# A spin mixer with a top-2 expert layer: one register load a group, bias rows by tile, and the fifth superblock's fields moved behind the experts

## The chip, the cores and the metric

The kernel runs on one core of one Trainium2 chip. The metric is the device time of one execution in microseconds (us); for the kernel before it is the median of three runs.

## The reference

What is computed, for x of 2 batches of 2048 tokens with 128 features; the result is the sum of x, the mixer and the expert layer, both fed with the normalised x:

```python
xn = _layernorm(x, axis=-1)
s = jnp.einsum('bni,oi->bno', xn, W_spin) + b_spin
mean_field = jnp.mean(s, axis=1, keepdims=True)
global_influence = jnp.einsum('bmd,od->bmo', mean_field, W_global)
energy_fields = jnp.einsum('bnd,od->bno', s, W_J)
scores = jnp.einsum('bnd,bmd->bnm', energy_fields, s) / jnp.sqrt(128.0)
local_field = jnp.einsum('bnm,bmd->bnd', softmax(scores), s)
mixer = jnp.tanh(beta * (s + global_influence + local_field))

top_vals, top_idx = jax.lax.top_k(xt @ Wg.T + bg, 2)        # 16 experts
rw = jax.nn.softmax(top_vals)
gu = jnp.einsum('th,ehf->tef', xt, Wgu) + bgu[None]
gate, up = jnp.minimum(gu[..., ::2], 7.0), jnp.clip(gu[..., 1::2], -7.0, 7.0)
out_e = jnp.einsum('tef,efh->teh', (up + 1.0) * gate * sigmoid(gate * 1.702), Wd) + bd[None]
experts = jnp.einsum('teh,te->th', out_e, cw)               # cw: rw on the two chosen experts
result = x + mixer + experts
```

## The kernel before

There is no scheduler: each engine has its own program, written in order, and semaphores with counts join them. Tables in the code (`s_order`, `e_order`, `ROUTE_AT`, `ADD_X_AT`, `field_at`) fix at which step which engine does what.

**Prologue.** SyncE (SP) loads x and the weights (L245 to 323, in an order by hand). VectorE and ScalarE normalise x in eight chunks (`moments`, `deviation`, `normalise`, the last at L733), TensorE turns the tokens so that features lie on partitions, and the weights are folded. ScalarE then loads the function table for the exponential (L795).

**Mixer.** The work goes in eight superblocks k of 512 queries, each against 16 tiles of 128 keys of its batch: 128 steps i = 16k + j. In a step TensorE makes the 128x512 scores as three products of fp32r halves (helper `three`, L457 to 459: high by high, high by low, low by high), ScalarE takes the exponential (L800) and copies the high half (L809), VectorE makes the low half (L942), and TensorE adds the values two steps later into a bank O. Ahead of each superblock the row maxima of some scores are taken (L511 on TensorE, L957 on VectorE), turned (L518) and copied by ScalarE as the shift of the exponent (L814). At the end of a superblock the sum is split into two halves, oTh by ScalarE (`values_hi`, L820) and oTl by VectorE (`values_lo`, L981). `fields` on TensorE (L605 to 607) multiplies them by the folded matrix with the global row in it, AEh and AEl, six fp32r products a call, two calls a superblock (steps 24 + 16k and 26 + 16k). `combine` on VectorE divides by the denominator and adds s (L987, L990), `squash` on ScalarE takes the tanh (L832). `global_in` on VectorE makes the global row of each batch as two halves (L974 to 977). The plain fp32 product of L591 makes it on TensorE.

**Routing.** VectorE and GpSimd choose two experts a token in 13 pieces at steps 10 to 29 and give each token a place in an array of 80 tiles of 128 slots, ordered by expert. Pieces 11 and 12 (L1101, L1103) make on one partition a table of 80 experts, written twice in `eid`: times the width of the weights and times that of the bias. GpSimd then scatters the tokens into the slots in DRAM by 64 indirect DMAs (L418).

**Experts.** They stand between steps 79 and 80 (`MOE_AT` is 80). 20 groups of four slot tiles pass; those in the middle are hardware loops on TensorE (L700), VectorE and SP with two groups an iteration. For a group TensorE turns the slots (L556), multiplies by gate and up of each tile's expert (12 products of 256 columns, `gate_up`), turns the gated product of the group before (L659) and multiplies by the down weights of the group two before (`down`): for each of four tiles one product of 128 columns that adds the bias (L667, ones by a matrix `wbd` with the two halves of the bias of each expert on two partitions and zeros elsewhere) and three of 128 columns. VectorE copies gate and up from PSUM (L1185, L1186), GpSimd multiplies (L437), VectorE finishes the gate (L1191) and makes low halves (L1115); ScalarE makes high halves (L826, L872), the gate's tanh (L878) and the scaled copy of the result (L885). SP loads the rows (L298) and stores the results (L302). The columns of weights are chosen by registers, loaded by L644 from `eid`: four of the group, four of two groups before and four of their bias:

```python
def expert_step(g, u, rows=True, results=True):
    columns = experts_of(g, 0, TOP_W)
    if results:
        down_w, down_b = experts_of(g - 2, 0, TOP_W), experts_of(g - 2, 1, TOP_B)
```

Before the first of these, TensorE makes `gate_up(0)` and the fields of superblock 4, which share a bank with the turned slots: `pe.wait_ge(e_free, e_no["F", 4, 1] + 1)` holds the turns of group 1 until both are combined. After the experts the steps 80 to 127 go on, while GpSimd gathers the results by 64 indirect DMAs (L448) and they are added and stored.

## Time and profile before

| | us |
|---|---|
| runs | 494.46, 499.33, 494.79 |
| median | 494.79 |
| the profiled execution | 493.05 |
| its span (first to last instruction) | 491.3 |
| busy in it: TensorE, VectorE, ScalarE, GpSimd | 368.9, 304.2, 254.2, 212.5 |

The profiled execution is a run of its own; its span is what the rows of the trace are counted in, from 0 to 491.3. Names of engines in rows: PE is TensorE (PEld its weight loads, PEldq and PEq its queues), DVE VectorE, ACT ScalarE, POOL GpSimd, SPq the DMA starts of SP. In brackets stands the idle time of the engine just before, and what ended it. The ends of products are modelled, and products overlap in the pipeline: the distance of starts tells what one costs.

### The profile page before, as it was taken

How to read it: one execution, taken by the hardware profiler on the slowest of the kernel's cores; microseconds unless marked ns; L12 is line 12 of the kernel's file. 1: busy time of each engine (PE TensorE's matmuls, PEld its weight loads, DVE VectorE, ACT ScalarE, POOL GpSimd, SP SyncE). 2: the span in 40 equal slices, each digit the busy share in tenths (PEclk: the TensorE clock that was granted, in tenths of full speed). 3: DMA queues.
4: the chain of work that ended last, by engine and by line, in shares of the span. 5: the costliest groups of instructions: out<-in, count | busy, mean ns of one | idle time of the engine just before them, and what ended most of it. 6: DMA issues, size and time to landing. Idle time of an engine off the chain costs nothing.

```text
span 491.3 us, 6386 instructions
## 1 busy us (share of the span) xinstructions
PE 368.9 (75%) x1910; PEld 302.0 (61%) x1912; DVE 304.2 (62%) x602; ACT 254.2 (52%) x517; POOL 212.5 (43%) x245
## 2 busy tenths in 40 slices
PE   2776998799516731799997899899988199397592
PEld 2564885577305520588886899899976076275472
DVE  4976779997315410596975776676675159174273
ACT  5756665556214210667772556656664156165371
POOL 5457922157776776000001433333327566517330
PEclk9877999999766965799997999999999789679596
DMA  6994000001110211000202243443232122105121
GB/s 169 352 375 174 0 1 1 23 17 49 55 53 16 75 51 50 1 22 0 66 3 62 65 128 103 111 129 107 63 93 62 43 65 63 44 28 113 31 43 44
DMA packets 36874, 36.24 MB, mean 74 GB/s; under 512 B 3600, under 2 KB 28656, under 8 KB 36848
## 3 DMA queue, kind: packets, MB, share of 16 engines
q1 hardware_dynamic: 32752, 27.53, 18.3%
q0 software_dynamic: 4096, 8.40, 6.4%
q8 instruction: 12, 0.20, 0.2%
q14 instruction: 14, 0.11, 0.1%
HBM read 19.10 MB, written 16.78 MB: 73 GB/s over the span
## 4 chain that ended last, share of the span: by engine, by line
PE 51%; DVE 20%; issue 14%; another core or an unknown queue 7%; ACT 5%; SPq 1%; DMA 1%; POOL 1%; DVEq 0%; ACTq 0%
PE PS L457 13%; PE PS L459 12%; PE PS L458 12%; PE PS L511 6%; DVE mx L957 5%; DVE pl L942 4%; PE PS L556 2%; PE PS L659 1%; PE PS L667 1%; ACT xy L885 1%; DVE gu_sb L1185 1%; DVE pl L1115 1%; ACT xn L733 1%; DVE stats L925 1%
## 5 line engine op out<-in xcount | busy, mean ns | idle before, releaser
L800 ACT ACTIVATE PS<-PS 128x512 f32<-128x512 f32 x128 | 74.7, 584 | 141.7 <-remote 64.1
L942 DVE TENSOR_TENSOR pl<-PS,ph 128x512 fp32r<-128x512 f32 x128 | 87.8, 686 | 64.7 <-issue 33.5
L957 DVE TENSOR_REDUCE mx<-PS 128x1 f32<-128x512 f32 x128 | 84.6, 683 | 57.4 <-PE PS L511 20.4
L809 ACT ACTIVATE ph<-PS 128x512 fp32r<-128x512 f32 x128 | 76.6, 598 | 12.1 <-ACT PS L800 0.4
L511 PE MATMUL PS<-xT,gq 128*128 128x512 f32 x128 | 53.1, 453 | 38.2 <-DVE mx L957 28.4
L457 PE MATMUL PS<-gq,xT 128*128 128x512 f32 x128 | 56.0, 437 | 26.3 <-DVE pl L942 12.6
L457 PE MATMUL PS<-ph,rows 128*128 128x512 f32 x128 | 55.1, 430 | 23.1 <-DVE pl L942 18.9
L418 POOL DMA_INDIRECT slots_x<-xn,posu x64 | 62.9, 983 | 19.8 <-issue 18.9
L511 PEld LDWEIGHTS PS<-xT,gq 128*128 128x128 f32 x128 | 25.9, 205 | 51.4 <-DVE mx L957 34.9
L458 PE MATMUL PS<-gq,xT 128*128 128x512 f32 x128 | 52.9, 413 | 0.0
L459 PE MATMUL PS<-gq,xT 128*128 128x512 f32 x128 | 52.9, 413 | 0.0
L458 PE MATMUL PS<-pl,rows 128*128 128x512 f32 x128 | 52.8, 412 | 0.0
L459 PE MATMUL PS<-ph,rows 128*128 128x512 f32 x128 | 52.4, 409 | 0.0
L437 POOL TENSOR_TENSOR gu_sb<-gu_sb 128x512 f32<-128x512 f32 x20 | 25.5, 1276 | 60.5 <-DVE gu_sb L1186 60.5
L448 POOL DMA_INDIRECT gy<-slots_y,posu x32 | 30.8, 962 | 38.8 <-DVE made L1125 30.6
L457 PEld LDWEIGHTS PS<-gq,xT 128*128 128x128 f32 x128 | 25.9, 203 | 34.5 <-issue 16.2
L457 PE MATMUL PS<-wh,ph 128*128 x160 | 46.9, 293 | 0.0
L457 PEld LDWEIGHTS PS<-ph,rows 128*128 128x128 f32 x128 | 25.5, 199 | 33.1 <-DVE pl L942 24.5
L458 PE MATMUL PS<-wl,ph 128*128 x160 | 45.1, 282 | 0.0
L459 PE MATMUL PS<-wh,pl 128*128 x160 | 45.0, 282 | 0.0
L448 POOL DMA_INDIRECT made<-slots_y,posu x32 | 30.6, 957 | 20.2 <-DMA slots_y<-xy 10.7
L1115 DVE TENSOR_TENSOR pl<-PS,ph 128x512 fp32r<-128x512 f32 x40 | 27.4, 686 | 9.7 <-ACT ph L826 8.8
(183 smaller groups left out, 727.5 us busy)
## 6 DMA issues: line engine op xcount, KB each, us to landing
slots_x<-xs SPq DMA_DIRECT2D x1, 5120.0 KB, 21.8
xy<-slots_x SPq DMA_DIRECT2D x20, 256.0 KB, 2.9
slots_y<-xy SPq DMA_DIRECT2D x20, 256.0 KB, 2.4
xn<-in_L_attn_x SPq DMA_DIRECT2D x8, 256.0 KB, 4.2
w_f<-in_L_ffn_Wgu SPq DMA_DIRECT2D x1, 2048.0 KB, 12.1
late<-in_L_ffn_Wgu SPq DMA_DIRECT2D x1, 2048.0 KB, 17.7
xs<-in_L_attn_x SPq DMA_DIRECT2D x8, 256.0 KB, 3.1
out_y<-made SPq DMA_DIRECT2D x8, 256.0 KB, 2.4
```

The costliest lines, as they stand in the source:

```text
L418: pool.indirect_dma_start(slots_x, bass.IndirectOffsetOnAxis(ap=posu[:, c, t:t + 1], axis=0), xn[:, t], None).then_inc(scat[c], 16)
L437: g.tensor_tensor(gu_sb[:, u, 1], gu_sb[:, u, 1], gu_sb[:, u, 0], ALU.mult).then_inc(au_ready, 1)
L448: pool.indirect_dma_start((made[:, k % 6], gy[:, k % 2])[c][:, t], None, slots_y, bass.IndirectOffsetOnAxis(ap=posu[:, c, 4 * k + t:4 * k ...
L457: mm(o, ah, bh, start=start, stop=False)
L458: mm(o, ah, bl, start=False, stop=False)
L459: return mm(o, al, bh, start=False, stop=stop)
L511: mm(o, gq[:, k % 3, 0, a * P:(a + 1) * P], xT[k // CB][:, 0, 512 * c:512 * c + 512], start=True, stop=True).then_inc(mx_fill, 1)
L800: A(S[:, n % 3], S[:, n % 3], ACT.Exp).then_inc(exp_done, 1)
L809: A(ph[:, i % RING], S[:, n % 3], ACT.Copy).then_inc(s_hi, 1)
L942: v.tensor_tensor(dst, S[:, n % 3], high.bitcast(F32), ALU.subtract).then_inc(s_lo, 1)
L957: v.tensor_reduce(mx4[:, a, c:c + 1], MX[:, n % 2], AX.X, ALU.max).then_inc(mx_free, 1)
L1115: v.tensor_tensor(pair[1], tiles4(T[:, bank]), pair[0].bitcast(F32), ALU.subtract).then_inc(t_lo, 1)
```

## The change

It has five parts.

1. One register load of eight a group. The table is made on 80 partitions (a comparison and a sum of 80 x 15), written to DRAM and read back twice, shifted by two groups, as `cols_of`; the bias's columns are no longer needed.
2. The bias. Its halves go to DRAM as rows; GpSimd gathers 80 of them by the table (one indirect DMA, after the first 32 scatters), SP writes them out by tile (`b_slots`) and loads for each group 512 columns on two partitions (`wb`). TensorE adds them by one product of 512 columns. `wbd` and its memset on GpSimd go.
3. The fields of superblock 4 move from the experts' entry to steps 88 and 90, with combine, tanh (step 92) and the addition of x (step 83 to 94).
4. The fields are two plain fp32 products a call, of one oT and one AE; `values_lo` and the low halves AEl go.
5. In the prologue the table load moves ahead of ScalarE's last spin copies, and `normalise(7)` behind the first shift row; TensorE makes 4, 6 and 4 products into an unused bank ahead of its waits (`idle_products`).

```diff
-                sp.dma_start(wbd[0:1].bitcast(F32), bd_hl[0].bitcast(F32)).then_inc(wbd_in, 16)
-                sp.dma_start(wbd[1:2].bitcast(F32), bd_hl[1].bitcast(F32)).then_inc(wbd_in, 16)
+                sp.dma_start(b_d.rearrange("e (s n) -> e s n", s=2), b_rows[0:NE].bitcast(F32)).then_inc(bd_kept, 16)
...
+                sp.dma_start(eid_d, eid[0:NSLOT_TILES]).then_inc(eid_kept, 16)
+                for at in range(2):
+                    sp.dma_start(cols_of[:, 2 * at:NG + 2 * at, 4 * at:4 * at + 4], four).then_inc(cols_in, 16)
...
+                def bias_in(g, u):
+                    if not (isinstance(g, int) and g < 2):
+                        sp.wait_ge(y_done, g - 1)
+                    sp.dma_start(wb[:, u].bitcast(F32), b_slots[:, bass.ds(512 * g, 512)]).then_inc(b_in[u], 16)
...
                     rows_in(2 * j + 1, 1)
                     results_out(2 * j, 0)
+                    bias_in(2 * j, 0)
                     rows_in(2 * j + 2, 0)
                     results_out(2 * j + 1, 1)
+                    bias_in(2 * j + 1, 1)
...
+                    pool.wait_ge(eid_ready, 1)
+                    pool.wait_ge(bd_kept, 16)
+                    pool.indirect_dma_start(b_rows[:].rearrange("t s n -> t (s n)").bitcast(F32), None, b_d,
+                                            bass.IndirectOffsetOnAxis(ap=eid_u[0:NSLOT_TILES], axis=0)).then_inc(b_found, 16)
...
+            def idle_products(n):
+
+                for _ in range(n):
+                    mm(O[:, 1], Hh[:], xT[0][:, 0, 0:512], start=True, stop=True)
...
-                    mm(o[:, a * w:(a + 1) * w], oTh[:, q], AEh[:, b], start=True, stop=False)
-                    mm(o[:, a * w:(a + 1) * w], oTl[:, q], AEh[:, b], start=False, stop=False)
-                    m = mm(o[:, a * w:a * w + D], oTh[:, q], AEl[:, b], start=False, stop=True)
+                    m = mm(o[:, a * w:(a + 1) * w], oT[:, q], AE[:, b], start=True, stop=True)
...
-            def down(u, at_w, at_b):
+            def down(g, u, columns):
                 gh, gl = gatedT[u]
+                pe.wait_ge(b_in[u], b_uses(g, u))
+                mm(O[:, u], onesr[0:2], wb[:, u], start=True, stop=False)
                 for a in range(4):
-                    cols = bass.ds(at_w[a] + F2, D)
-                    o = O[:, u, a * P:(a + 1) * P]
-                    mm(o, onesr[:], wbd2[:, bass.ds(at_b[a], D)], start=True, stop=False)
-                    m = three(o, gh[:, a], gl[:, a], wh2[:, cols], wl2[:, cols], start=False)
+                    cols = bass.ds(columns[a] + F2, D)
+                    m = three(O[:, u, a * P:(a + 1) * P], gh[:, a], gl[:, a], wh2[:, cols], wl2[:, cols], start=False, stop=a == 3)
...
             gate_up(0, columns)
-            fields(4, 0)
-            fields(4, 1)
-            pe.wait_ge(e_free, e_no["F", 4, 1] + 1)
+            pe.wait_ge(e_free, e_no["F", 3, 1] + 1)
...
-            def values_lo(k):
-                dve.wait_ge(o_hi, k + 1)
-                v.tensor_tensor(oTl[:], O[:, k % 2], oTh[:].bitcast(F32), ALU.subtract).then_inc(o_lo, 1)
...
-                    link(v.tensor_tensor(at_or_after, bc(iot[0:1, :], size, 2), bc(ends[0:1, 0:NE - 1], size, 1), ALU.is_ge))
+                    link(v.tensor_tensor(small[0:NSLOT_TILES, 3, 0:NE - 1], pidx[0:NSLOT_TILES].broadcast_to([NSLOT_TILES, NE - 1]),
+                                         ends[0:NSLOT_TILES, 0:NE - 1], ALU.is_ge))
...
-            ADD_X_AT = {40: 0, 54: 1, 66: 2, 78: 3, 83: 4, 110: 5, 126: 6}
+            ADD_X_AT = {40: 0, 54: 1, 66: 2, 78: 3, 94: 4, 110: 5, 126: 6}
```

In the order of instructions, TensorE's program at the loop's head, before (`eid` is the table of experts, L700 the loop, L556 the turns of slots; REGISTER_ALU and ISA rows are its registers' work):

```order
L700 UNCONDITIONAL_BRANCH
L700 ISA
L644 TENSOR_LOAD eid
L644 ISA
L644 TENSOR_LOAD eid
L644 ISA
L644 TENSOR_LOAD eid
L677 ISA
L554 REGISTER_ALU [waits t_lo]
L556 MATMUL PS<-ident,xy 128x128 [waits ones_in]
```

The same place in the changed kernel, where the loop is L734, the load L681 and the turns L594:

```order
L734 UNCONDITIONAL_BRANCH
L734 ISA
L681 TENSOR_LOAD cols_of
L714 ISA
L592 REGISTER_ALU [waits t_lo]
L594 MATMUL PS<-ident,xy 128x128 [waits ones_in]
```

Two of the three loads ahead of the turns are gone, and the one left reads `cols_of`.

TensorE's program at the experts' entry, before: the second of the two fields calls behind `gate_up(0)` (L605 to 607; the first reads the same, with the same waits) and the first load of the next group:

```order
L605 MATMUL PS<-AEh,oTh 128x130 [waits grow_ready,o_lo,e_free]
L606 MATMUL PS<-AEh,oTl 128x130
L607 MATMUL PS<-AEl,oTh 128x128
L605 MATMUL PS<-AEh,oTh 128x130
L606 MATMUL PS<-AEh,oTl 128x130
L607 MATMUL PS<-AEl,oTh 128x128
L644 TENSOR_LOAD eid [waits e_free]
```

And in the changed kernel, from the last products of `gate_up(0)` (L487 to 489) to the turns of group 1's slots (L594):

```order
L487 MATMUL PS<-wh,ph 128x256
L488 REGISTER_ALU
L488 MATMUL PS<-wl,ph 128x256
L489 MATMUL PS<-wh,pl 128x256
L681 TENSOR_LOAD cols_of [waits e_free]
L594 MATMUL PS<-ident,xy 128x128 [waits ones_in,t_lo]
L594 MATMUL PS<-ident,xy 128x128 x3
```

The twelve products of the fields have left the place; the wait on e_free that stays is for superblock 3's combines.

ScalarE's program at the end of the prologue, before (L750 copies spins, L733 normalises, L795 loads the table, L814 copies the shift row, L800 is the first exponential):

```order
L750 ACTIVATE sl<-PS 128x288 [waits e_fill] x2
L733 ACTIVATE xn<-xn,shift,rstd 128x127 [waits rstd_ready]
L733 ACTIVATE xn<-xn,shift,rstd 128x127 x3
L795 ACT_TABLE_LOAD
L795 ACTIVATE warm<-epsc 128x1
L814 ACTIVATE gq<-PS 1x512 [waits mx_fill]
L800 ACTIVATE PS<-PS 128x512 [waits s_fill]
```

In the changed kernel (the same lines are L784, L767, L819, L847 and L833; the table load stands eight rows higher, behind `deviation(7)`):

```order
L784 ACTIVATE sl<-PS 128x288 [waits e_fill] x2
L847 ACTIVATE gq<-PS 1x512 [waits mx_fill]
L767 ACTIVATE xn<-xn,shift,rstd 128x127 [waits rstd_ready]
L767 ACTIVATE xn<-xn,shift,rstd 128x127 x3
L833 ACTIVATE PS<-PS 128x512 [waits s_fill]
```

The shift row now stands directly behind the spins, the last normalisation between it and the first exponential.

## Rows read from the trace of the kernel before

**Rows 1.** Stretches: length, busy (count) PE, PEld, DVE, ACT, POOL; PEclk, DMA, GB/s.
```profile
43.28:104.60 61.32, 54.92 (x261) 42.70 (x261) 52.47 (x101) 37.89 (x72) 28.39 (x16) 0.98 0.03 9
124.60:154.40 29.80, 10.51 (x28) 7.37 (x27) 6.88 (x11) 6.44 (x12) 21.89 (x25) 0.62 0.12 40
199.75:260.32 60.57, 59.99 (x277) 48.75 (x275) 49.77 (x89) 44.46 (x78) 0.88 (x6) 0.97 0.08 24
260.32:285.49 25.17, 20.97 (x153) 20.07 (x153) 16.34 (x29) 10.84 (x23) 7.30 (x13) 0.86 0.25 69
285.49:345.19 59.70, 54.78 (x468) 53.65 (x469) 41.90 (x65) 36.70 (x92) 20.47 (x40) 1.00 0.40 110
```

**Rows 2.** Timeline, expert loop: start, us, engine, line, what, [idle before].
```profile
308.93 0.65 PE L556 MATMUL PS<-ident,xy 128*128 128x128 f32 x4 [0.79 <-DVE pl L1115]
...
311.04 0.69 DVE L1185 TENSOR_SCALAR gu_sb<-PS 128x512 f32<-128x512 f32 x1
...
313.07 0.65 PE L556 MATMUL PS<-ident,xy 128*128 128x128 f32 x4
...
314.54 0.39 SPq L302 DMA_DIRECT2D slots_y<-xy  x1
...
314.88 0.69 DVE L1115 TENSOR_TENSOR pl<-PS,ph 128x512 fp32r<-128x512 f32 x1 [0.40 <-ACT ph L826]
...
315.36 0.31 PE L667 MATMUL PS<-wbd,onesr 128*128 x1
...
315.49 0.68 DVE L1185 TENSOR_SCALAR gu_sb<-PS 128x512 f32<-128x512 f32 x1
...
318.13 0.32 PE L556 MATMUL PS<-ident,xy 128*128 128x128 f32 x1 [0.80 <-DVE pl L1115]
```

**Rows 3.** Line 644, register loads: count, ns min/median/max, first and last start.
```profile
L644 PEldq TENSOR_LOAD <-eid x60: 327/331/517, 259.4 to 355.1; - x60
```

**Rows 4.** Order of time at the loop's entry.
```profile
261.85 0.30 PE L605 MATMUL PS<-AEh,oTh 128*128 128x130 f32 x1
...
263.42 1.26 POOL L437 TENSOR_TENSOR gu_sb<-gu_sb 128x512 f32<-128x512 f32 x1 [3.87 <-DVE gu_sb L1186]
...
266.00 0.68 DVE L1191 SCALAR_TENSOR_TENSOR gu_sb<-th,gu_sb 128x512 f32<-128x512 f32 x1
...
266.62 1.09 PE L556 MATMUL PS<-ident,xy 128*128 128x128 f32 x4 [1.40 <-DVE sl L990]
```

**Rows 5.** Order of time, the plain fp32 product of line 591.
```profile
71.15 0.38 PE L591 MATMUL PS<-Cg,wglT 128*128 128x128 f32 x2
```

**Rows 6.** VectorE by line and form: busy us, mean ns; idle before.
```profile
L981 DVE TENSOR_TENSOR oTl<-PS,oTh 128x512 fp32r<-128x512 f32 x8 | 5.5, 683 | 2.8 <-ACT oTh L820 2.8
...
L1101 DVE TENSOR_TENSOR late<-iot,ends 1x1200 f32<-1x1200 int32 x1 | 1.4, 1385 | 0.0
...
L977 DVE TENSOR_TENSOR AEl<-grow,AEh 1x128 fp32r<-1x128 f32 x2 | 0.6, 280 | 0.1
```

**Rows 7.** Order of time at the end, a product of the last fields call.
```profile
484.17 0.41 PE L606 MATMUL PS<-AEh,oTl 128*128 128x130 f32 x1
```

**Rows 8.** Order of time in the prologue, up to the first score.
```profile
37.86 1.63 ACT L733 ACTIVATE xn<-xn,shift,rstd 128x127 f32<-128x127 f32 x4
...
38.01 0.63 PE L518 MATMUL PS<-ident,nmz 128*128 128x128 f32 x4 [0.49 <-DVE nmz L962]
39.51 1.28 ACT L795 ACT_TABLE_LOAD   x1
...
41.63 0.77 PE L457 MATMUL PS<-gq,xT 128*128 128x512 f32 x1 [2.99 <-ACT gq L814]
...
42.19 0.63 PE L458 MATMUL PS<-gq,xT 128*128 128x512 f32 x1
```

**Rows 9.** DMA issues: count, KB each, median us from issue to landing.
```profile
wbd<-oTl SPq DMA_DIRECT2D x1, 8.0 KB, 3.8
```

**Rows 10.** Order of time on ScalarE under GpSimd's first run of indirect DMAs.
```profile
142.31 0.58 ACT L800 ACTIVATE PS<-PS 128x512 f32<-128x512 f32 x1 [10.86 <-remote]
```

More of the change, by code:

```diff
@@ L97, in build @@
         RGh, RGl = sb("RGh", [P, AC], F32R), sb("RGl", [P, AC], F32R)
-        AEh, AEl = sb("AEh", [P, NB, D + 2], F32R), sb("AEl", [P, NB, D], F32R)
+        AE = sb("AE", [P, NB, D + 2])
         brow = sb("brow", [1, P])
-        grow = sb("grow", [1, NB, P])
         wglT, Cg = sb("wglT", [P, P]), sb("Cg", [P, P])
@@ L128, in build @@
         MASK = bufs[6].rearrange("p (e t) -> p e t", e=NE)
-        count_of = bufs[5][0:1, 0:NSLOT_TILES]
         small = bufs[7][:, 0:5 * NE].rearrange("p (k e) -> p k e", e=NE)
+        count_of = small[0:NSLOT_TILES, 2, 0:1]
         rev, j128 = bufs[7][:, 5 * NE:6 * NE], bufs[7][:, 6 * NE:6 * NE + NT]
@@ L190, in field_at @@
             k, r = divmod(i - 24, TB)
-            return (k, r // 2) if k >= 0 and r in (0, 2) and k not in (4, 7) else None
+            return (k, r // 2) if k >= 0 and r in (0, 2) and k != 7 else None
         def query_at(i):
@@ L287, in _ @@
                 sp.wait_ge(e_fill, e_no["R", 1] + 1)
-                for k in range(1, 5):
-                    tokens_in(k)
+                tokens_in(1)
+                sp.wait_ge(eid_ready, 1)
+                sp.dma_start(eid_d, eid[0:NSLOT_TILES]).then_inc(eid_kept, 16)
+                sp.wait_ge(eid_kept, 16)
+                four = eid_d.rearrange("(o g a) z -> o g (a z)", o=1, a=4)
+                for at in range(2):
+                    sp.dma_start(cols_of[:, 2 * at:NG + 2 * at, 4 * at:4 * at + 4], four).then_inc(cols_in, 16)
+                tokens_in(2)
+                tokens_in(3)
+                sp.wait_ge(b_found, 16)
+                sp.dma_start(b_slots.rearrange("s (t n) -> t s n", t=NSLOT_TILES), b_rows[:].bitcast(F32)).then_inc(b_kept, 16)
+                def bias_in(g, u):
+                    if not (isinstance(g, int) and g < 2):
+                        sp.wait_ge(y_done, g - 1)
+                    sp.dma_start(wb[:, u].bitcast(F32), b_slots[:, bass.ds(512 * g, 512)]).then_inc(b_in[u], 16)
+                sp.wait_ge(b_kept, 16)
+                bias_in(0, 0)
+                bias_in(1, 1)
+                tokens_in(4)
                 for c in range(2):
@@ L639, in _, with experts_of @@
                 step(i)
-            wh2, wl2, wbd2 = (w[:].rearrange("p e n -> p (e n)") for w in (wh, wl, wbd))
-            def experts_of(g, table, top):
+            wh2, wl2 = (w[:].rearrange("p e n -> p (e n)") for w in (wh, wl))
+            columns_of = cols_of[:].rearrange("o g n -> o (g n)")
+            def experts_of(first, count):
                 _, columns = nc.values_load_multi_w_load_instructions(
-                    eid[0:1, table, bass.ds(4 * g, 4)], engines=(mybir.EngineType.PE,), min_val=0, max_val=top,
+                    columns_of[:, bass.ds(first, count)], engines=(mybir.EngineType.PE,), min_val=0, max_val=(NE - 1) * WC,
                     skip_runtime_bounds_check_because="the chip's own list of experts")
@@ L679, in expert_step @@
                     turn_slots(1 - u, 0, g + 2)
-                gate_up(u, columns)
+                gate_up(u, columns[0:4])
                 turn_gated(g - 1, 1 - u, 1 if rows else 0)
                 if results:
-                    down(u, down_w, down_b)
+                    down(g - 2, u, columns[4:8])
             values(MOE_AT - 2)
             values(MOE_AT - 1)
-            pe.wait_ge(eid_ready, 1)
-            columns = experts_of(0, 0, TOP_W)
+            pe.wait_ge(cols_in, 32)
+            columns = experts_of(0, 4)
             pe.wait_ge(w_lo, 4)
-            pe.wait_ge(wbd_in, 32)
             pe.wait_ge(t_lo, rows_fill(0) + 1)
@@ L848, in step @@
                     values_hi(k - 1)
-                if j == 12 and k and k != 5:
+                if j == 12 and k:
                     squash(k - 1)
@@ L888, in _ @@
             sigmoid_half(0, 0)
-            squash(4)
             for n in range(1, NG):
@@ L973, in global_in @@
                 dve.wait_ge(w_cut, 1)
[L974 to L981 removed]
+                v.tensor_tensor(AE[0:1, b, 0:D], E[0:1, 0:P], brow[:], ALU.add).then_inc(e_free, 1)
             def combine(k, h):
@@ L1012, in _ @@
             dve.wait_ge(w_out, 2)
-            v.tensor_tensor(RGl[:], O[:, 0, 0:AC], RGh[:].bitcast(F32), ALU.subtract)
-            for b in range(NB):
-                ins = v.tensor_tensor(AEl[:, b], O[:, 0, 0:D], AEh[:, b, 0:D].bitcast(F32), ALU.subtract)
-            ins.then_inc(w_cut, 1)
+            v.tensor_tensor(RGl[:], O[:, 0, 0:AC], RGh[:].bitcast(F32), ALU.subtract).then_inc(w_cut, 1)
             tokens_lo(2)
@@ L1150, in step @@
                         shifts(k + 1)
-                if j == 3 and k and k != 5:
-                    values_lo(k - 1)
                 if field_at(i):
@@ L1178, in _ @@
             slot_lo(1, 1, slotT[1])
-            values_lo(4)
             def gate_up(g, u):
@@ L1201, in _ @@
             gate_up(0, 0)
-            combine(4, 0)
-            combine(4, 1)
             expert_step(1, 1)
@@ L1217, in _ @@
             prob_lo(STEPS - 1)
-            values_lo(7)
             combine(7, 0)
```

85 lines of the change are left out of this document (43 added, 42 removed).

## Prediction

> **What bounds the kernel now.** I read first the busy tenths of the engines over the span, then the busy time by stretch, then the order of time inside the expert loop, at its entry and in the prologue, then rows by line and form. The tenths show TensorE near full in some stretches and with holes between them; the stretches say what the holes are [rows 1]. In 43 to 105 us VectorE has 52.47 of 61.32: the routing sits on it, and what is taken from it there shortens the stretch. In 124.6 to 154.4 TensorE has 10.51 of 29.80 while GpSimd's indirect DMAs have 21.89: everything but GpSimd nearly stands still. The change adds one indirect DMA there and takes none away. In 199.75 to 260.32 TensorE has 59.99 of 60.57 in 277 products, 0.217 us each: only fewer products help. In 285.49 to 345.19 thirteen groups of the expert loop pass, 4.59 us each, in 468 products, 0.117 us each; TensorE lacks 4.92 us.
>
> In the loop [rows 2] one group takes 4.14 us (turns of slots at 308.93 and 313.07) and the next 5.06 (to 318.13), a pair 9.20. At the loop's head, ahead of 318.13, TensorE idles 0.80. What stands on its queue there are register loads, 60 in all and 0.331 us each [rows 3], three a group: the first three after the branch lie open, the three of the pair's other group run ahead of the array.
>
> **The change part by part.** The sum is made against the profiled execution, 493.05 us (span 491.3 and 1.75 around it), which is 1.74 under the median of the runs.
>
> *Register loads.* Three loads of four registers become one of eight. The trace has none of eight: it may cost the same 0.331 or, if each register counts, 0.66; three cost 0.99. So the head's 0.80 shrinks to something between 0.14 and 0.47. I keep both ends, as the row doesn't tell a load's fixed part from its registers.
>
> The Trainium skill (Runtime: NRT & Kernel Launch, "Instruction fetch mechanics") has register loads at about 200 ns for each register, in bulk too. By that four would take 0.8 us, where the row has 0.331, so the trace disagrees with it; by that rule eight would take 1.6 us, more than the three loads do now, the head's gap would not shrink, and the whole would lose some 4 us of the forecast's gain (an estimate from that page; case D has the same effect from rows).
>
> *Bias.* Four products of 128 columns, with register operations between them, give way to one of 512: 4 x 0.117 - 0.217 = 0.25 us a group. The array's period falls from 4.14 to 3.89, a pair to 2 x 3.89 and 0.14 to 0.47 at the head: 7.9 to 8.25.
>
> *What is late next.* The circle of VectorE and GpSimd (the two copies of gate and up, the product on GpSimd, the gate, the slots' copy): 311.04 to 315.49 is 4.45, of which 0.40 was a wait for ScalarE behind the slower TensorE [rows 2]. That leaves 4.05 a group, 8.1 a pair, about the array's own. I take 8.1: 1.10 less a pair, six pairs at that rate, -6.6; bounds 7.9 and 8.6 a pair, -7.8 to -3.6.
>
> *The entry.* Now TensorE ends gate_up at 261.85, runs the fields' six products, waits for VectorE's combine, runs six more, waits 1.40 for the second combine, and the turns of slots for the next group start at 266.62 [rows 4]. GpSimd's product is done at 263.42 + 1.26 = 264.68, but VectorE's gate on it starts at 266.00, behind the combines. Without fields and combines the turns start after one load, at some 262.4 (-4.2), and the gate at 264.7, 1.3 sooner; so the groups behind are 4.2 ahead in full, with the gate's own 1.3 close enough behind not to hold them for more than a part of that. The clock granted was 0.86 in 260.32 to 285.49 against 1.00 in the loop [rows 1]: 0.14 x 25.17 = 3.5 us of clock are missing, and TensorE had idled before; I take 1.3 of it back. Together -5.5, bounds -3.5 and -7. At the loop's end two of four loads (0.66) and the bias products of two groups (0.5) go, -1.2, and in the groups written out 0.4. The experts' part: -6.6 - 5.5 - 1.2 - 0.4 = -13.7.
>
> *The fields later.* The two calls now stand at steps 88 and 90, the squash at 92, the add at 94, each with what it issues: two combines on VectorE (0.61 + 0.17 each), a tanh on ScalarE, and the add's order on GpSimd. There the kernel runs under GpSimd's gathers and waits already. +0 to +2; I take +1.0.
>
> *Fields in plain fp32.* Six products become two, each recorded as two passes. The only plain fp32 product in the trace, of 128 columns, has two records of 0.38 together [rows 5]; their ends are modelled, so a product holds the array 0.22 to 0.38, a call 0.44 to 0.76, against 6 x 0.117 = 0.70 before. I take 0.54, 0.16 less a call: four calls in the stretch where TensorE is the bound -0.6, four for superblocks 5 and 6 -0.6, two at the end -0.3. Upper bound: +0.06 a call, +0.6 in all.
>
> *What VectorE loses.* values_lo goes, 0.683 us in each of eight superblocks, and AEl's rows, 0.280, with the copy ahead of each (taken as 0.28 too); the route's two pieces on one partition, 1.385 us the first, become 80 x 15 [rows 6]. In 43 to 105, where VectorE is the bound, one values_lo and two of the pairs go: 0.68 + 1.12 = -1.8. Of the route's 2 x 1.385 some 0.2 each stay, since a lane has 15 numbers where it had 1200: -2.4 at most, nothing if the stop behind it eats it; -1.8 taken. In 200 to 260 VectorE isn't the bound, -0.2, and -0.2 in the steps after the experts. At the end values_lo(7) stands alone between ScalarE's copy and the fields, -0.7, and the last products ran at half clock, 0.41 a record [rows 7]: -0.4.
>
> *Prologue.* Four parts of a normalisation, 1.63 together, and the table load, 1.28, stand between the turned shifts (38.01 + 0.63 = 38.64) and ScalarE's shift row, and the first score waits 2.99 for that row, to 41.63 [rows 8]. Both leave that place: row at 38.7, 0.57 for the copy, first score at 39.3, -2.3. Its products ran at 0.63 a record, the half clock; the idle products fill TensorE's wait ahead of it, and half a microsecond more comes back: -2.8. Bounds -1.5 (the normalisation, now ahead of the first exponential, holds that) and -4. The table load is covered by ScalarE's waits for VectorE where it now stands; without that cover 1.3 is lost.
>
> *DMAs.* SP gets five starts more ahead of the experts (a table out, two back, the rows of the bias), all done some 100 us before they are wanted, and one a group in the loop. There a bias load follows the results' store (issued at 314.54 for 0.39, with the overhead of an issue some 2.2 us after the turns of 313.07), and is wanted by the first bias product of the following step, 315.36 - 313.07 = 2.29 after its turns [rows 2]. So it has one period, 4.1 us. The nearest small load landed in 3.8 [rows 9]. Cost nothing, by a narrow margin.
>
> Sum: prologue -2.8, to step 26 -1.8, route -1.8, stretch 200 to 260 -0.8, experts -13.7, steps 80 to 127 +0.2 (1.0 - 0.6 - 0.2), end -1.4 (0.7 + 0.4 + 0.3): -22.1. That is 471 for the profiled execution and, with 1.74, 473 for the median.
>
> Not in the sum are the stops under GpSimd's indirect DMAs: the longest wait of an exponential in them is 10.86 [rows 10]. Steps that come sooner may fall out of such a stop or into one; I leave that at nothing and put 8 to either side into the range.
>
> **The rivals.** (A) Another circle holds the loop at 8.6 a pair. For it: VectorE's 41.90 and ScalarE's 36.70 of 59.70, whose orders may hide waits; against it: the 0.40 was plainly a wait behind TensorE. Ten pairs at +0.5, and an entry of -3.5: +7, 480. (B) One step more falls into a stop: +10, 483; as well one less, 463. For it: the stops' lengths; nothing in the rows says when one begins. (C) Slower: the bias load lands late and holds TensorE in each of 18 groups, and nothing else can run there. The period is then the landing less 0.1. It decides above 5.7: 18 x (5.6 - 4.05) = 28 eats the 22 and the one per cent. At 6.0, between one such landing and two in a row (7.6), the period is 5.9: 18 x 1.85 = +33, 506. Against it: 3.8 [rows 9] is the slower of that pair. (D) The change doesn't do what it says: a load of eight takes as long as the three did. The pair falls by the bias alone, 0.5; 6 x 0.6 = 3.6 lost, and 1.5 at entry and end: 478.
>
> **How the numbers follow.** Forecast 0.55 (its own range 467 to 480), A 0.16, B 0.14 (half to each side), C 0.06, D 0.09. The range 462 to 486 takes in A, B and D and leaves out C and two mishaps together, some 0.15. One per cent, 4.95 us, is about what a measurement of this kernel tells from no change. Faster by more: all but C and the worst of A with B, 0.87; within it 0.07; slower 0.06.
>
> **What would show it.** Right: turns of slots 8.1 apart over a pair, one load a group at 0.33 to 0.66; the turns behind the first gate_up without a wait on the combine; the first score 2 to 3 us sooner; the fields at steps 88 and 90 with no idle TensorE above 1 us; a fields call at about 0.54. Wrong: a bias product that waits for a DMA, a pair above 8.6, a load of eight above 0.66, or stops that take more or fewer steps than now.

## The result: a third of the forecast gain

The changed kernel takes 490.43 us (median of 10 runs, 483.32 to 492.14), the kernel before 496.28 (median of 10, 492.31 to 504.1). The ratio is 0.9837, with a 95% interval of 0.9779 to 0.9895: 8 us less (5 to 11), where 22 were forecast. The ratio compares fast runs alone, those within 1.5% of the fastest of the same kernel (the changed kernel's profiled execution, at 490.82, just misses that), while the medians of all ten are 5.9 us apart. 490 lies outside the range of 462 to 486. The profiled execution took 490.82 us, its span 488.8.

The start of the exponential of each step is the ruler that both traces have. The table has the differences of those starts in the two profiled executions, and what the forecast had for the stretch:

| stretch | before, us | changed, us | difference | forecast |
|---|---|---|---|---|
| to step 0 | 43.28 | 41.63 | -1.65 | -2.8 |
| 0 to 26 | 61.77 | 58.86 | -2.9 | -1.8 |
| 26 to 50 | 100.64 | 109.40 | +8.8 | -1.8 |
| 50 to 79 | 51.69 | 50.60 | -1.1 | -0.8 |
| 79 to 80 (the experts) | 96.96 | 90.67 | -6.3 | -13.7 |
| 80 to 127 | 122.76 | 124.86 | +2.1 | +0.2 |
| 127 to the end of the span | 14.2 | 12.8 | -1.4 | -1.4 |

Three stretches are off: 26 to 50 by 10.6, the experts by 7.4, the steps behind them by 1.9. All others are within 1.2.

**Steps 26 to 50.** The timeline of ScalarE in the changed kernel, steps 29 to 33 (L833 is the exponential; in brackets the idle time before it; "remote" stands for a release that the profile doesn't place):

```profile
107.66 0.58 ACT L833 ACTIVATE PS<-PS 128x512 f32<-128x512 f32 x1
...
112.42 0.58 ACT L833 ACTIVATE PS<-PS 128x512 f32<-128x512 f32 x1 [3.02 <-PE PS L489]
...
115.98 0.58 ACT L833 ACTIVATE PS<-PS 128x512 f32<-128x512 f32 x1 [2.29 <-remote]
...
125.14 0.58 ACT L833 ACTIVATE PS<-PS 128x512 f32<-128x512 f32 x1 [7.88 <-remote]
...
143.42 0.58 ACT L833 ACTIVATE PS<-PS 128x512 f32<-128x512 f32 x1 [16.73 <-remote]
```

The kernel before, steps 30, 34 and 35:

```profile
115.08 0.58 ACT L800 ACTIVATE PS<-PS 128x512 f32<-128x512 f32 x1
...
122.59 0.58 ACT L800 ACTIVATE PS<-PS 128x512 f32<-128x512 f32 x1 [1.71 <-PE PS L459]
...
129.67 0.58 ACT L800 ACTIVATE PS<-PS 128x512 f32<-128x512 f32 x1 [4.80 <-remote]
```

In the changed kernel step 30 comes 4.76 us after step 29, step 33 18.3 after step 32. Such a stretch, in which each step waits for several us while GpSimd scatters, is called a stop here. GpSimd's first scatter starts at 100.84 here, 105.2 before; the stop sets in 7 us behind it, where the kernel before ran freely to step 34 (122.59), 17 us behind it ([rows 10] has its step 36). What the program has in that place: the routing's last pieces on VectorE, now of 80 x 15 [rows 6 had 1385 ns]:

```profile
105.73 0.16 DVE L1122 TENSOR_TENSOR late<-pidx,ends 80x15 f32<-80x15 int32 x1
...
107.80 0.15 DVE L1125 TENSOR_REDUCE late<-late 80x1 f32<-80x15 f32 x1
```

They take 0.16 and 0.15, some 0.2 each in the forecast, and 2.4 us of VectorE's time are gone.

**The experts.** The loop in the changed kernel, one group on TensorE (L594 turns the slots, L696 the gated product, L702 is the bias, L487 the first of the down products; PEld rows are weight loads), against [rows 2]:

```profile
307.69 0.62 PE L594 MATMUL PS<-ident,xy 128*128 128x128 f32 x4
...
309.58 0.60 PE L696 MATMUL PS<-ident,gu_sb 128*128 128x128 f32 x4
...
310.11 0.18 PEld L702 LDWEIGHTS PS<-wb,onesr 2*128 2x128 f32 x1 [0.17 <-issue]
310.11 0.49 PE L702 MATMUL PS<-wb,onesr 2*128 2x512 f32 x1
...
310.53 0.19 PEld L487 LDWEIGHTS PS<-wh,ph 128*128 128x128 f32 x1 [0.24 <-issue]
310.53 0.33 PE L487 MATMUL PS<-wh,ph 128*128 x1
```

A group starts every 4.24 us, and TensorE is never idle. From the turns of the gated product to the bias 0.53 pass, to the next product 0.42 more; before, the first bias product followed its turns after 0.36 and each product of 128 columns cost 0.11 to 0.12:

```profile
315.00 0.60 PE L659 MATMUL PS<-ident,gu_sb 128*128 128x128 f32 x4
...
315.36 0.31 PE L667 MATMUL PS<-wbd,onesr 128*128 x1
```

The weight load of the bias, with 2 rows, doesn't run ahead: it starts at 310.11, at about the modelled end of the turns (310.18), and the next load of 128 rows at 310.53, at about that of the bias (310.60).

The register load, by its line, against [rows 3]:

```profile
L681 PEldq TENSOR_LOAD <-cols_of x22: 333/596/764, 262.5 to 351.2; - x22
```

0.596 us for eight where four took 0.331, and no idle time of TensorE at the loop's head. By the Trainium skill (Runtime: NRT & Kernel Launch, "Instruction fetch mechanics") four more registers would be 0.8 us (an estimate). Here they are 0.27, so that figure doesn't hold for these loads, whose table `cols_of` lies in SBUF.

The entry, by stretches from one turn of slots to the next (columns as in [rows 1]: length, busy time and count of PE, PEld, DVE, ACT, POOL, then the granted clock):

```profile
264.86:269.33 4.47, 2.68 (x23) 2.27 (x21) 2.81 (x5) 1.20 (x3) 1.50 (x3) 1.00 0.21 62
269.33:275.76 6.43, 5.28 (x34) 4.67 (x34) 4.68 (x9) 2.64 (x5) 2.94 (x5) 0.87 0.14 41
275.76:282.29 6.53, 6.53 (x34) 5.76 (x35) 3.43 (x6) 2.75 (x7) 1.54 (x4) 0.61 0.29 81
282.29:341.56 59.27, 59.27 (x465) 53.58 (x464) 44.27 (x70) 40.06 (x98) 22.95 (x41) 1.00 0.43 121
```

Groups 2 and 3 ran with a mean clock of 0.87 and 0.61, the second of them busy throughout, so the lower level cost most of the 2.3 us that it is longer than a group of the loop. In the kernel before it lay ahead of the turns of group 1 and in that group:

```profile
261.85:266.62 4.77, 1.97 (x14) 1.67 (x13) 3.29 (x9) 1.13 (x2) 1.50 (x3) 0.79 0.00 0
266.62:270.92 4.30, 4.29 (x20) 4.30 (x21) 1.36 (x3) 0.81 (x2) 0.00 (x0) 0.50 0.20 61
```

Group 1 took 4.30 us there at the lower level throughout and takes 4.47 here at 1.00, where TensorE works for 2.68 of them: the lower level cost little in that place.

**The prologue.** The turned shifts (L548), ScalarE's shift row, the first score, the first exponential, against [rows 8]:

```profile
38.93 0.63 PE L548 MATMUL PS<-ident,nmz 128*128 128x128 f32 x4 [0.23 <-DVE nmz L993]
...
39.59 0.59 ACT L847 ACTIVATE gq<-PS 1x512 fp32r<-1x512 f32 x1 [0.45 <-PE PS L548]
...
40.33 0.47 PE L487 MATMUL PS<-gq,xT 128*128 128x512 f32 x1
...
41.63 0.57 ACT L833 ACTIVATE PS<-PS 128x512 f32<-128x512 f32 x1
```

The score starts at 40.33 rather than 39.3, since the maxima are ready 0.9 later than before (the turned shifts at 38.93 where they were at 38.01), and its products start 0.24 to 0.30 apart, no longer at half clock. By step 1 the gain is 2.98.

### The profile page after: what moved, and what is told of

Read it like the earlier page. It is cut to its first block, busy times and chain, and to the rows that moved or that the text cites. A ratio compares the mean times of both kernels' runs of the same rounds, so it can differ in the third digit from the quotient of the medians.

```text
span 488.8 us, 6130 instructions
## 1 busy us (share of the span) xinstructions
PE 369.9 (76%) x1832; PEld 296.3 (61%) x1834; DVE 295.9 (61%) x588; ACT 254.8 (52%) x517; POOL 212.7 (44%) x246
## 4 chain that ended last, share of the span: by engine, by line
PE 52%; another core or an unknown queue 19%; DVE 18%; ACT 6%; issue 2%; POOL 1%; SPq 1%; DMA 1%; ACTq 0%; DVEq 0%
PE PS L487 14%; PE PS L489 13%; PE PS L488 12%; DVE mx L988 6%; PE PS L541 5%; DVE pl L973 4%; ACT ph L842 2%; PE PS L696 2%; PE PS L702 2%; PE PS L594 2%; ACT PS L833 2%; PE PS L643 1%; PE PS L554 1%; POOL gu_sb L467 1%
## 5 line engine op out<-in xcount | busy, mean ns | idle before, releaser
L833 ACT ACTIVATE PS<-PS 128x512 f32<-128x512 f32 x128 | 74.8, 584 | 147.3 <-remote 78.5
L973 DVE TENSOR_TENSOR pl<-PS,ph 128x512 fp32r<-128x512 f32 x128 | 87.8, 687 | 78.1 <-ACT ph L842 62.0
L487 PE MATMUL PS<-ph,rows 128*128 128x512 f32 x128 | 55.9, 437 | 31.0 <-DVE pl L973 18.9
L487 PE MATMUL PS<-gq,xT 128*128 128x512 f32 x128 | 55.9, 437 | 8.8 <-issue 7.7
L489 PE MATMUL PS<-ph,rows 128*128 128x512 f32 x128 | 53.0, 414 | 0.0
L489 PE MATMUL PS<-gq,xT 128*128 128x512 f32 x128 | 52.6, 411 | 0.0
L487 PEld LDWEIGHTS PS<-ph,rows 128*128 128x128 f32 x128 | 26.0, 203 | 42.0 <-DVE pl L973 23.8
L487 PE MATMUL PS<-wh,ph 128*128 x160 | 48.2, 301 | 0.0
L489 PE MATMUL PS<-wh,pl 128*128 x160 | 45.5, 284 | 0.0
L455 POOL COPY w_slot<-xy 128x4 f32<-128x4 f32 x20 | 5.8, 289 | 69.6 <-DMA xy<-slots_x 69.4
L487 PEld LDWEIGHTS PS<-gq,xT 128*128 128x128 f32 x128 | 25.8, 201 | 15.9 <-issue 10.2
```

The lines of the kernel that those rows point to most:

```text
L487: mm(o, ah, bh, start=start, stop=False)
L489: return mm(o, al, bh, start=False, stop=stop)
L833: A(S[:, n % 3], S[:, n % 3], ACT.Exp).then_inc(exp_done, 1)
L973: v.tensor_tensor(dst, S[:, n % 3], high.bitcast(F32), ALU.subtract).then_inc(s_lo, 1)
```

## The experiments

Each was timed beside the kernel before on the same chip, whose medians were 497.2 to 498.9; times are medians of 4 to 10 runs (2 where the kernel before was run again). Useless operations that an experiment adds have results that nothing reads.

**The changed kernel again, and the bias product on 128 rows.** The first is unaltered. The second:

```diff
-        wb = sb("wb", [2, 2, 512], F32R)
+        wb = sb("wb", [P, 2, 512], F32R)
...
+            g.memset(wb[:].bitcast(F32), 0.0).then_inc(wb_clear, 1)
...
-                mm(O[:, u], onesr[0:2], wb[:, u], start=True, stop=False)
+                mm(O[:, u], onesr[:], wb[:, u], start=True, stop=False)
```

> The changed kernel unaltered, a second profile beside the three edits of this call. Theory (the stops under GpSimd's indirect DMAs fall by the timing of the program, not by chance): the first stop again begins near 110 us, steps 0 to 29 come 5.6 us sooner than before, step 46 near 202 us, turns of slots 4.24 us apart in the loop, half clock between 274 and 282 us; time 483 to 492. Rival (chance): the first stop begins elsewhere, between 108 and 125 us, and the span moves with it by up to 10 us.

> The bias product with 128 rows instead of 2 (ones against a buffer that is zero but for its first two partitions), all else as changed. Theory (TensorE empties before and after a weight load of another number of rows): the distance from the last turn of the gated product to the first down product falls from 0.62 us to 0.33, the group from 4.24 to 3.95 to 4.05 us, the loop's seven iterations by 3 to 4 us. Rival (512 columns, or the wait for the bias load, cost that): 4.24 stays.

Unaltered: 490.85 us, the first stop at step 30 again, steps 26 to 50 in 109.1 (109.4). So where the stop begins belongs to the program. What did not repeat is the entry's clock:

```profile
268.33:274.33 6.00, 5.88 (x34) 5.06 (x34) 4.73 (x8) 2.64 (x5) 2.51 (x4) 0.72 0.15 44
```

0.72 in one group only, and the experts took 88.0 us, 2.7 less than in the first profile. With 128 rows: 483.97 us, ratio 0.9636 (0.9542 to 0.973). The group on TensorE, from the gated turns (L698) to the bias (L704) and the first down product (L489), and the loop's stretch of 14 groups:

```profile
307.15 0.60 PE L698 MATMUL PS<-ident,gu_sb 128*128 128x128 f32 x4
...
307.51 0.47 PE L704 MATMUL PS<-wb,onesr 128*128 128x512 f32 x1
...
307.82 0.22 PE L489 MATMUL PS<-wh,ph 128*128 x1
```
```profile
277.01:333.37 56.36, 55.50 (x463) 53.88 (x463) 43.74 (x71) 38.92 (x98) 23.45 (x43) 1.00 0.46 131
```

The distances are 0.36, as before the change, and 0.31 for the 512 columns: 0.28 less a group than with two rows. 56.36 / 14 = 4.03 a group, a pair 8.06, against the forecast's 8.1. TensorE is busy for 55.50 of the 56.36, so it sets this period, and not VectorE's circle. The experts take 83.7 us, 13.3 less than before, where the forecast had 13.7. The theory holds: it was the two rows.

The Trainium skill (TensorE: Matmul & The Clock Gate, "LDWEIGHTS (loading the stationary operand)") has the time of a weight load as one of columns, whatever the rows. The durations agree (0.18 for 2 rows, 0.19 for 128). They aren't what the two rows cost, though: that shows in the distance of starts, 0.28 longer in the two-row kernel.

**Products in the entry's waits.**

```diff
+                for _ in range(idle):
+                    mm(O[:, 1], Hh[:], xT[1][:, 0, 0:512], start=True, stop=True)
...
-            expert_step(1, 1, results=False)
-            expert_step(2, 0)
+            expert_step(1, 1, results=False, idle=7)
+            expert_step(2, 0, idle=5)
```

> The changed kernel with 7 and 5 products of 512 columns into an unused bank, where TensorE waits 1.67 and 1.15 us for the gates of groups 0 and 1. Theory (the half clock of groups 2 and 3 follows that idling): the clock stays at 1.00 from 264 to 286 us, the groups at 6.43 and 6.53 us fall to some 5.3 and 4.25, 3 to 3.5 us less up to the loop. Rival (the half clock comes from elsewhere): 6.4 and 6.5 stay, or the products hold the gates up and the entry gets longer by up to 1.

487.61 us. The clock was 1.00 in these groups, and they took 5.60 and 4.23. But the unaltered kernel had 6.00 and 4.24 in its second profile, so the gain is 0.4 us against that execution and 3.1 against the first; the kernel with 128 rows had 1.00 and 5.21 without any such products. That idling leads to the lower level is likely, not shown.

**The table's transfers later.** SP's `eid_d` and `cols_of` transfers stand behind the wait for all scatters.

> The changed kernel with SP's three table transfers sent after GpSimd's scatters instead of at step 29, in the first run of indirect DMAs. Theory (the transfer of 80 single numbers, issued 1.4 us ahead of the first stop, brings it on): the first stop begins at 116 to 122 us in place of 110, step 46 comes 5 to 9 us sooner, time 478 to 486. Rival (the stop has nothing to do with it): stop at 110 again, step 46 within 2 us of the changed kernel's.

488.31 us, the stop at step 30, steps 26 to 50 in 108.3: the rival. In the changed kernel the transfers don't bring the stop on.

**The kernel before again, and the old prologue.** The latter takes the three `idle_products` out and puts `normalise(7)` and the table load back ahead of the shift row.

> The kernel before, unaltered, for a second profile of it. Theory (where the first stop begins belongs to the program): the first stop begins at step 34 or 35 again, some 17 us after GpSimd's first scatter, step 46 at 198 to 201 us. Rival (chance): it begins at another step, as early as step 30.

> The changed kernel with the prologue of before (table load and last normalisation ahead of the shift row, no idle products). Theory (the stops eat what the prologue gives, since the second run of scatters ends when GpSimd is through): step 0 comes 2.3 us later, step 50 within 1.5 us of the changed kernel's 209 to 210, time within 0.3%. Rival (the prologue's gain goes through to the end): all steps and the end 2.3 to 2.6 us later. Third (the earlier prologue moved the first stop from step 34 to step 30): the stop begins at step 34 again and step 50 comes 4 us sooner.

The kernel before: 495.84 us, free to step 33 or 34 again (122.0 and 125.5, 16 to 20 us behind the first scatter; 34 or 35 was expected). Step 50 is at 210.2, though, where the first profile had 205.7: 0.8 of that was there at step 26, and the rest came from step 38 on, not in one stop. The old prologue: step 0 at 43.0, 1.3 to 2.1 later, stop at step 30, steps 26 to 50 in 108.8, and 488.95 us at the end, no more than the changed kernel. So the third theory falls. The theory that the stops eat the prologue's 2 us isn't borne out either: at step 50 they are still there (211.6 against 209.9 and 208.9 in the changed kernel). At the kernel's end they can't be told from its spread.

**VectorE's long operations again, in four forms.** At steps 27 and 29, beside the new pieces: both operations of 1x1200; the first alone; four additions of 128x512, as long; the first with 15 numbers instead of 1200. A fifth run has ScalarE's copies earlier, at steps 30 to 33. The first form:

```diff
                 elif piece == 11:
+                    link(v.tensor_tensor(at_or_after, bc(iot[0:1, :], size, 2), bc(ends[0:1, 0:NE - 1], size, 1), ALU.is_ge))
...
                 elif piece == 12:
+                    link(v.tensor_reduce(bufs[5][0:1, 0:NSLOT_TILES], at_or_after, AX.X, ALU.add))
```

> The changed kernel with the two operations of 1x1200 of before on VectorE again at steps 27 and 29, beside the new ones, their result unused. Theory (the first stop begins sooner because the routing's end on VectorE came sooner): the first stop begins at step 33 to 35, step 50 at 204 to 207 us, 3 to 5 us less at the end. Rival: the stop at step 30 stays, and steps 30 on come 0 to 2.5 us later.

> The changed kernel with ScalarE's four copies of the second batch's rows, for which GpSimd waits between its two runs of scatters, at steps 30 to 33 instead of 34 to 37. Theory (the gap between the runs, 8 us before and 16 after, is set by how many of these steps are still to come when the first run ends): the gap falls to 6 to 9 us and step 50 comes 4 to 8 us sooner. Rival (the work of the steps is only moved, and the time that runs freely after the start of a run is what counts): gap shorter, step 50 within 2 us of the changed kernel's.

> The changed kernel with two useless additions of 128x512 on VectorE in each of the routing's last two pieces, about as long as the 1x1200 operations of before but on all partitions. Theory (what delays the first stop is that the steps behind come later, whatever VectorE does meanwhile): the first stop begins at step 33 or 34, step 50 at 204 to 207 us. Rival (the form on one partition matters): the stop at step 30 stays, step 50 at 208 to 211.

> The changed kernel with only the first of the two operations of 1x1200 on VectorE again, at step 27. Theory (each holds the stop off by about as much): the first stop begins at step 31 to 33, between the changed kernel and the one with both. Rival (the second alone matters, or the first alone): stop at step 30 as in the changed kernel, or at 33 to 34 as with both.

> The changed kernel with the same useless operation at step 27 as in the one with the first operation alone, of 15 numbers instead of 1200, so that VectorE's program is the same but for the size. Theory (the 1.39 us on one partition hold the stop off): steps 26 to 50 take 107 to 110 us as in the changed kernel, time 487 to 492. Rival (one more instruction in VectorE's program, or one more wait, shifts it): steps 26 to 50 take 98 to 106, time 476 to 482.

| kernel | time, us | first step from 30 on that is over 3 us behind the one before | steps 26 to 50, us | steps 80 to 127, us |
|---|---|---|---|---|
| changed (two profiles) | 490.4, 490.9 | 30 | 109.4, 109.1 | 124.9, 128.1 |
| both of 1x1200 | 487.45 | 33 | 105.5 | 125.4 |
| first of 1x1200 | 478.13 | 34 | 100.9 | 122.0 |
| four of 128x512 | 489.86 | 31 | 108.3 | 126.6 |
| one of 1x15 | 483.40 | 30 | 108.4 | 118.1 |
| copies at 30 to 33 | 489.65 | 30 | 108.7 | 127.8 |

Steps 30, 31, 34 and 35 with the first operation alone:

```profile
110.22 0.58 ACT L833 ACTIVATE PS<-PS 128x512 f32<-128x512 f32 x1
...
111.58 0.58 ACT L833 ACTIVATE PS<-PS 128x512 f32<-128x512 f32 x1
...
118.42 0.58 ACT L833 ACTIVATE PS<-PS 128x512 f32<-128x512 f32 x1 [2.40 <-issue]
...
125.47 0.58 ACT L833 ACTIVATE PS<-PS 128x512 f32<-128x512 f32 x1 [4.77 <-remote]
```

Step 31 is 1.36 behind step 30; the stop sets in at 115 to 118 us, 15 to 18 behind the first scatter (100.14), as before the change. With 15 numbers it is at step 30 again, so neither the instruction nor its wait does it but the size of the operation, 1.39 us. Four wide operations of the same length, which bring step 29 just as late (8.3 us behind the first scatter in both), move it by one step only: being late explains a part at most.

GpSimd's rows show one thing that goes with it. The fifth scatter, with the first operation alone (VectorE's operation runs from 105.03 to 106.42 there) and in the changed kernel:

```profile
105.45 1.80 POOL L448 DMA_INDIRECT slots_x<-xn,posu  x1 [0.31 <-issue]
```
```profile
106.15 0.96 POOL L448 DMA_INDIRECT slots_x<-xn,posu  x1 [0.31 <-issue]
```

In all eight profiles with an operation of 1x1200 at step 27 this scatter takes 1.8 us, and the next one starts 0.8 later than it would; the second operation, the sum at step 29, does no such thing. The four wide ones lengthen two scatters, to 1.09 and 1.42. In the other eleven profiles every scatter of this run but the first takes 0.96. So the later stop may come of GpSimd's pause rather than of VectorE's time. No run makes GpSimd pause by other means, so that isn't shown.

At the kernel's end the gain is less plain than in steps 26 to 50. The first operation alone gives a median 12 us under the changed kernel's, but both give 3, and the one of 15 numbers, with its stop at step 30, gives 7. Moving the copies (the gap between the two runs fell from 16 to 8 us) gave nothing: the steps in the gap are only done later.

**The kernel before with the short pieces alone.** Pieces 11 and 12 on 80 partitions, with an iota for them on GpSimd, and the table through DRAM and back into `eid`; nothing else:

```diff
...
-                    link(v.tensor_reduce(count_of, at_or_after, AX.X, ALU.add))
-                    v.tensor_scalar(eid[:, 0], count_of, float(WC), None, ALU.mult)
-                    v.tensor_scalar(eid[:, 1], count_of, float(D), None, ALU.mult).then_inc(eid_ready, 1)
+                    link(v.tensor_reduce(count_of, small[0:NSLOT_TILES, 3, 0:NE - 1], AX.X, ALU.add))
+                    v.tensor_scalar(eid_r[0:NSLOT_TILES, 0:1], count_of, float(WC), None, ALU.mult)
+                    v.tensor_scalar(eid_r[0:NSLOT_TILES, 1:2], count_of, float(D), None, ALU.mult).then_inc(eid_ready, 1)
```

> The kernel before with one part of the change alone: the routing's last two pieces on 80 partitions, the table read back by SP. Theory (this part brings the first stop forward, so that its 2.4 us of VectorE's time cost more than they give): the first stop begins at step 30 or 31, step 50 at 207 to 211 us, the loop as before, 1 to 4 us slower than the kernel before. Rival (other parts of the change move the stop): it begins at step 33 to 35, step 50 1 to 2.5 us sooner than before, 0 to 2 us faster.

505.82 us where the kernel before beside it had 497.97: 7.9 more in the medians, and 8 to 17 by the ratio of 1.0255 (1.0163 to 1.0347), more than the theory had. Its steps 29 to 31 (L811 is the exponential):

```profile
111.29 0.58 ACT L811 ACTIVATE PS<-PS 128x512 f32<-128x512 f32 x1
...
115.90 0.58 ACT L811 ACTIVATE PS<-PS 128x512 f32<-128x512 f32 x1 [2.88 <-PE PS L470]
...
120.94 0.58 ACT L811 ACTIVATE PS<-PS 128x512 f32<-128x512 f32 x1 [3.77 <-PE PS L470]
```

The stop at step 30, as in the changed kernel; steps 26 to 50 take 107.0 (100.6 and 104.4 in the two profiles of before), steps 80 to 127 129.7 (122.8, 124.5). So the part that takes 2.4 us from VectorE costs this kernel 8 us or more. 2.6 to 6.4 of that lie in steps 26 to 50, where the theory had them, and 5 to 7 behind the experts, which no run here explains.

**The fields back at the entry; two loads.**

> The changed kernel with the fields of superblock 4, their combines, the squash and the addition back at the experts' entry, still in plain fp32. Theory (the move gives what the entry waited, 3.5 to 5 us, and costs up to 2 in the steps behind): steps 79 to 80 take 91 to 93 us in place of 88, steps 80 to 127 take 124 to 126 in place of 127; the end within 3 us. Rival (the entry is bound by VectorE's and GpSimd's gates all the same): steps 79 to 80 unchanged within 1.5 us.

> The bias product of 128 rows and the two operations of 1x1200, with the fields of superblock 4 back at the experts' entry. Theory (the move gives at the entry what it costs later): steps 79 to 80 take 3 us more than the 84.3 of the kernel without this edit, steps 80 to 127 take 1 to 3 less, time within 1% of it. Rival (the move is worth its 3 us): 3 us slower throughout.

> The changed kernel with the bias product of 128 rows and two loads of four registers a group in place of one of eight. Theory (the joined load gives what the loop's head waited): TensorE idles 0.2 to 0.5 us at the loop's head, a pair 8.3 to 8.5 us in place of 8.06. Rival (two loads hide as well as one): a pair stays at 8.06.

Fields back: 490.21 us, the experts 90.9 (90.7 and 88.0 in the changed kernel's two profiles), steps 80 to 127 124.6 (124.9 and 128.1). On the kernel with the bias on 128 rows and both long operations: 477.52 against 478.04, the experts 87.6 against 84.3, the steps behind 118.1 against 115.6. So moving the fields does give the experts some 3 us, and the time at the end doesn't show them; that the steps behind take them back is seen against the changed kernel's second profile, and not in the second pair. Two loads of four, with 128 rows: 483.02 us against 483.97, the same. The turns at the loop's head and those of the next group:

```profile
304.32 0.65 PE L596 MATMUL PS<-ident,xy 128*128 128x128 f32 x4 [0.29 <-DVE pl L1139]
...
308.24 0.65 PE L596 MATMUL PS<-ident,xy 128*128 128x128 f32 x4
```

TensorE idles 0.29 at the head and a pair takes 8.23 instead of 8.06: seven pairs, 1.2 us. That is what joining the loads gives there; the theory's 8.3 to 8.5 was too much: of a second load of 0.33 only half shows, 0.17 a pair.

**What adds up.** 128 rows for the bias together with both long operations, with the first alone, and with that and the fields back:

> The changed kernel with the bias product of 128 rows and the two operations of 1x1200 again on VectorE. Theory (the two gains add): groups 4.03 us apart, the first stop at step 33 or 34, time 474 to 480, 1 to 3% under the changed kernel. Rival (the stop's gain is of one execution): time 482 to 485, as with the bias product alone.

> The changed kernel with the bias product of 128 rows and the first of the two operations of 1x1200 again on VectorE. Theory (the two add: 6 us from the bias product, 12 from the later stop): time 468 to 476, the lowest of all here. Rival (the stops take the bias product's gain back): 476 to 480, as with either alone.

> The same with the fields of superblock 4 back at the experts' entry. Theory (the move of the fields is worth nothing here): within 1% of the kernel without this edit. Rival: 3 us slower.

478.04, 476.13 and 477.95 us; the ratios are 0.9677 (0.9422 to 0.9932), 0.9532 (0.9493 to 0.957) and 0.9557 (0.9519 to 0.9596). The kernel with 128 rows and the first operation alone beats both kernels: 14 us under the changed one, in the rival's and not in the theory's range by a hair. The bias product's 7 us and the 12 of the first operation alone don't add to 19: on the kernel with 128 rows (483.97) the long operations give 5.9 and 7.8. The three take the experts in 84.3, 83.9 and, with the fields back, 87.6 us; they differ most in steps 26 to 50 (105.7, 102.5, 101.3) and 80 to 127 (115.6, 124.6, 120.1), under GpSimd's indirect DMAs.

## Why the forecast was wrong

*The step that failed: "I leave that at nothing".* The forecast costed the short routing pieces at -1.8 and left the stops out of the sum, with 8 us to either side. Where the stop begins isn't a matter of chance. In all eight profiles that have an operation of 1x1200 at step 27 (the kernel before, twice, and six of the experiments) steps 26 to 50 take 98.7 to 105.7 us, 102.5 on average; in all twelve without it 107.0 to 110.0, 108.7 on average. So this term is +6 in place of -1.8 (+8.8 in the first pair of profiles), and the short pieces themselves are what makes it: put alone into the kernel before they bring the stop forward to step 30, and the first of the long operations, put back, holds it off to step 34. Rival B had the mechanism, more steps in a stop, and about its price, +10, but as an accident of either sign.

*The bias term had the wrong sign.* 4 x 0.117 - 0.217 counted columns. The product of two rows keeps its neighbours' weight loads from running ahead, and a group went from 4.14 to 4.24 on TensorE instead of 3.89. With 128 rows the group is 4.03 and the experts 83.7: without the two rows the loop is what the forecast added up for TensorE, 7.9 to 8.25 a pair. That the pair, 8.06, is also near the 8.1 that the forecast took from VectorE's circle is luck, since TensorE was never held up by that circle. The two rows cost 0.2 us a group, some 4 in the experts' stretch, and 7 in the medians (490.85 to 483.97).

*The entry.* The turns of group 1 start 4.9 us sooner against the last turns ahead of the experts (3.88 behind them, 8.75 before), where 4.2 was forecast. Of the clock's 1.3 nothing came back in the first profile, where the lower level had moved into groups that TensorE bounds; in the second the experts take 88.0, 4.7 more than forecast, and the bias accounts for 4.3 of that (88.0 against 83.7).

*As forecast, or near it:* the loads (0.596 in 0.33 to 0.66, no wait at the head), fp32 fields (a call's four records start 0.11 apart and end after 0.61, 0.54 taken), the end (-1.4 in the first pair of profiles, -1.8 in the second), steps 50 to 79. VectorE's relief to step 26 was larger, -2.9 for -1.8. The prologue gave 1.65 and 3.0 in the two pairs of profiles, for 2.8. What the moved fields cost behind the experts stays open: kernels with and without the move differ there by -2.6 to +4.5 us, where +1.0 was forecast. Rival A, another circle, is out: a pair took 8.47, but TensorE was busy for all of 59.27 us. Rival C didn't come: no bias product waits for its load. Rival D is out, by the load's 0.596.

*Open:* what a stop is. In it ScalarE waits for a product that ended 3 us earlier (step 30 starts at 112.42; the last product of its scores ended at 109.45), and GpSimd's scatters go on at 1.27 us each:

```profile
109.06 0.39 PE L489 MATMUL PS<-gq,xT 128*128 128x512 f32 x1
```

Why the operation of 1x1200 holds the stop off, by GpSimd's pause or otherwise, and why the steps behind the experts took anything from 115.6 to 129.7 us, the runs don't say; the kernel with 15 numbers had 118.1 there without holding off the first stop, so the two aren't one effect.

## What to carry to other kernels

Count an operand's rows as well as its columns: one small product of two rows among products of 128 took 0.28 us more here than one padded with zeros to 128. A stretch in which everything waits on one engine's run is not neutral ground: what arrives earlier may only meet the stop earlier, so a saving just ahead of it has to be tried alone before it is added to a sum. And when one profile shows a clock or a stop, take a second one before it carries a term.

## What was not expected of the hardware

- A weight load of 2 rows behind one of 128 started only at about the end of the products ahead (310.11), and the next of 128 rows 0.42 later; with 128 rows throughout that distance is 0.31, and the one from the turns 0.36 instead of 0.53.
- Taking 2.4 us of VectorE's one-partition work from under a run of indirect DMAs made the kernel 1.6 to 3.5% slower. With such an operation, even one whose result nothing reads, steps 26 to 50 took 102.5 us on average, without it 108.7.
- One VectorE operation of 1x1200 made the indirect DMA that GpSimd issued beside it take 1.8 us instead of 0.96; the sum of 1x1200 at step 29 did not.
- The lower clock at the entry differed between two executions of the same program: 0.87 and 0.61 in two groups, then 0.72 in one.
